# First pair of a Strassen-like FFN product: the last weight sums read elsewhere and made later, tile 3's products moved ahead

## The diff under test

The weight rows of portion j = 3 are loaded into the quarter of `wf_hi` and `wf_lo` that no product of the pairs reads (rows 0 to 3, second half of the columns), once the last direct FFN product is done (s_g2), and no longer into `xn_b` and `form_tok`. Their sums are split after tile 2's forms A22 and S1 and after tile 3's second u, instead of before tile 2's second h2. The first split part of each portion is in `params`, no longer in `form_sum`. Tile 3's first x1 gets its own buffer (in `residual`), so it doesn't wait for `attn(2, 1)`. Tile 3's `s4(3, 0)` goes ahead of `ffn_end(1, 1)`, and TensorE's list has `attn(3, 0)` ahead of `s4(3, 1)`, with `product_1(2)` ahead of `project_pair(2)`. Cut to the core:

```diff
@@ -159,6 +159,8 @@
         combined = stage[:, :, :].rearrange("p a b -> p (a b)").bitcast(F16)\
             .rearrange("p (f s k o) -> p f s k o", f=4, s=2, k=KB // 2)
         again = [xn_b[:, :], form_tok[:, 2:4, :, :].rearrange("p a s l -> p (a s l)").bitcast(F32)]
+        last_again = [w[:, :, :].rearrange("p a b -> p (a b)").bitcast(F32)
+                      .rearrange("p (a b) -> p a b", b=HALF)[:, 0:KB // 2, HALF // 2:HALF] for w in (wf_hi, wf_lo)]
         wg_gap = params[:, 0:KB // 2 * G].rearrange("p (k o) -> p k o", o=G)
         bias_square, lora_top, lora_power, lora_down, lora_up, gate_unscale = (lora_stat[:, k:k + 1] for k in range(6))
 
@@ -168,8 +170,12 @@
         def by_token(buffer, part):
             return buffer.bitcast(F16).rearrange("p (s l) -> p s l", s=2)[:, part, :]
 
-        def x1_part(part, first=False):
-            return (x2[:, 1, :] if first else x1[:, :]).bitcast(F16).rearrange("p (s k t) -> p s k t", s=2, k=KB)[:, part, :, :]
+        def x1_part(part, home):
+            return home.bitcast(F16).rearrange("p (s k t) -> p s k t", s=2, k=KB)[:, part, :, :]
+
+        def x1_home(t, i):
+            homes = {(0, 1): x2[:, 1, :], (FIRST + 1, 0): residual[:, 1, 0, :]}
+            return homes[t, i] if isinstance(t, int) and (t, i) in homes else x1[:, :]
 
...
@@ -184,13 +190,25 @@
         def form_slot(f):
             return {A11: 0, A12: 1, A22: 2, S1: 3, S2: 0, S4: 1, S3: 3}[f]
 
-        def sum_rows(f):
-            return {T1: again[0][:, 0:HALF], T3: again[1][:, 0:HALF], T2: again[1][:, HALF:L],
-                    T4: again[0][:, HALF:L]}[f]
-
-        def sum_tok(f):
-            flat = form_sum[:, :] if f == T1 else forms[:, 3 + f, :]
-            return flat.bitcast(F16)
+        def again_rows(j):
+            return last_again if j == 3 else again
+
+        def again_half(j, a, column):
+            if j == 3:
+                return last_again[a][:, 2 * column:2 * column + 2, :]
+            return again[a][:, column * HALF:(column + 1) * HALF]
+
+        def sum_rows(j, f):
+            return {T1: again_half(j, 0, 0), T3: again_half(j, 1, 0), T2: again_half(j, 1, 1), T4: again_half(j, 0, 1)}[f]
+
+        def sum_tok(j, f):
+            if f == T1:
+                return params[:, HALF:L].bitcast(F16)
+            return forms[:, S2 if f == T4 and j == 3 else 3 + f, :].bitcast(F16)
+
+        def sum_part(j, f, part):
+            flat = sum_tok(j, f)[:, part * HALF:(part + 1) * HALF]
+            return flat.rearrange("p (a b) -> p a b", b=HALF // 2) if j == 3 else flat
 
 
         ps_g1 = ctx.enter_context(nc.psum_tensor("ps_g1", [P, 2, HALF], F32))
@@ -447,15 +465,17 @@
 
             def turn_x1(t, i):
 
-                first = (t, i) == (0, 1)
-                if first:
+                home = x1_home(t, i)
+                if isinstance(t, int) and (t, i) == (0, 1):
                     sp.wait_ge(s_wt, 5)
+                elif isinstance(t, int) and (t, i) == (FIRST + 1, 0):
+                    sp.wait_ge(s_out[0], 64 * FIRST)
                 else:
                     at_least(sp, s_g1, 2 * t + i)
                 sp.wait_ge(s_hi1, 2 * t + i + 1)
-                sp.dma_start_transpose(x1_part(0, first), by_token(x1_tok[:, :], 0)).then_inc(s_x1, 16)
+                sp.dma_start_transpose(x1_part(0, home), by_token(x1_tok[:, :], 0)).then_inc(s_x1, 16)
                 sp.wait_ge(s_lo1, 2 * t + i + 1)
-                sp.dma_start_transpose(x1_part(1, first), by_token(x1_tok[:, :], 1)).then_inc(s_x1, 16)
+                sp.dma_start_transpose(x1_part(1, home), by_token(x1_tok[:, :], 1)).then_inc(s_x1, 16)
 
             def turn_lora(t, i):
 
@@ -496,9 +516,12 @@
 
             def load_again(j):
 
-                at_least(sp, s_sum_lo, 4 * j)
+                if j == 3:
+                    sp.wait_ge(s_g2, 2 * FIRST)
+                else:
+                    at_least(sp, s_sum_lo, 4 * j)
                 for half in range(2):
-                    sp.dma_start(again[half], ffn_rows[j + KB // 2 * half]).then_inc(s_again, 16)
+                    sp.dma_start(again_rows(j)[half], ffn_rows[j + KB // 2 * half]).then_inc(s_again, 16)
 
             def turn_sums(j):
 
...
             def turn_form(t, f, lowered, used):
 
                 sp.wait_ge(s_form_lo, LOWERED * (t - FIRST) + lowered)
                 if isinstance(t, int) and t == FIRST:
                     sp.wait_ge(s_g2, 2 * FIRST - 1 if f <= A12 else 2 * FIRST)
-                    if f > S2:
-                        sp.wait_ge(s_sum_t, 256)
+                    if f >= S2:
+                        sp.wait_ge(s_sum_t, 192 if f == A22 else 256)
                 else:
                     sp.wait_ge(s_product, EACH * (t - FIRST - 1) + used)
                 sp.dma_start_transpose(
@@ -613,14 +636,14 @@
             load_x(4)
             turn_x1(2, 1)
             turn_lora(1, 1)
-            turn_first_forms(2)
             turn_sums(2)
             load_again(3)
+            turn_x1(3, 0)
+            turn_first_forms(2)
             store(1, 1)
-            turn_x1(3, 0)
             turn_x(4)
+            turn_second_forms(2)
             turn_sums(3)
-            turn_second_forms(2)
 
...
@@ -697,7 +720,7 @@
                 for k in ks:
                     for part, ws in ((0, wa_hi), (0, wa_lo), (1, wa_hi)):
                         for o in halves:
-                            mm = pe.matmul(ps[:, o, :], x1_part(part, ps is ps_g2)[:, k, :], ws[:, k, o * HALF:(o + 1) * HALF],
+                            mm = pe.matmul(ps[:, o, :], x1_part(part, x1_home(t, i))[:, k, :], ws[:, k, o * HALF:(o + 1) * HALF],
                                            start=k == 0 and part == 0 and ws is wa_hi,
                                            stop=k == KB - 1 and part == 1)
                 return mm
@@ -837,12 +860,14 @@
             ffn_end(0, 0)
             turn_x(2)
 
-            def step(t, i):
+            def step(t, i, ahead=False):
                 b = before(t, i)
                 s4(*after(t, i))
                 attn(t, i)
                 project(*b)
                 ffn_part(*b, range(KB))
+                if ahead:
+                    s4(t + 1, i)
                 ffn_end(*b)
 
...
+            def pair_step(t):
 
                 s4(t, 1)
-                if ended:
-                    last_lora(t - 2)
+                last_lora(t - 2)
                 attn(t, 0)
                 project_pair(t - 1)
...
@@ -962,10 +986,18 @@
 
             step(1, 0)
             step(1, 1)
-            step(2, 0)
-            s4(3, 0)
+            step(2, 0, ahead=True)
             attn(2, 1)
-            pair_step(3, ended=False)
+            attn(3, 0)
+            s4(3, 1)
+            product_1(2)
+            project_pair(2)
+            product_2(2)
+            product_5(2)
+            product_6(2)
+            s4(4, 0)
+            attn(3, 1)
+            second_products(2)
             with pe.Fori(4, TILES - 1) as t:
                 pair_step(t)
             t = TILES - 1
@@ -1202,10 +1234,12 @@
 
             def high_sums(j):
 
+                if j == 0:
+                    act.wait_ge(s_lbt, 16)
                 for f in (T1, T3, T2, T4):
                     act.wait_ge(s_sum, 4 * j + f + 1)
                     at_least(act, s_sum_t, 64 * j)
-                    act.activation(sum_tok(f)[:, 0:HALF], sum_rows(f), ACT.Copy, scale=scale[:, 1:2])\
+                    act.activation(sum_part(j, f, 0), sum_rows(j, f), ACT.Copy, scale=scale[:, 1:2])\
                         .then_inc(s_sum_hi, 1)
 
             def high_first(t):
@@ -1225,7 +1259,7 @@
                 if f == A22:
                     act.wait_ge(s_xn2, 2 * t + 2)
                     if isinstance(t, int) and t == FIRST:
-                        act.wait_ge(s_sum_lo, 16)
+                        act.wait_ge(s_sum_lo, 12)
                     else:
...
-            def first_half(t, p, waves=True, paired=True):
+            def first_half(t, p, waves=True, paired=True, sums=False):
 
                 square_1(t, 1)
                 rstd_guess(t, 1, stat_1, s_ssq1, s_log1, s_y1, m_eps)
@@ -1279,6 +1313,8 @@
                     high_u(t + 1, 0)
                 if paired:
                     high_form(t - 1, S3, 4)
+                if sums:
+                    high_sums(2)
                 high_first(t)
 
             def second_half(t, p, waves=True, sums=False, x=True):
@@ -1291,14 +1327,14 @@
                     sines(t + 1, 1)
                     if x:
                         split_x(t + 2)
-                if sums:
-                    high_sums(3)
                 square_2(t, 1, p)
                 rstd_guess(t, 1, stat_2, s_ssq2, s_log2, s_y2)
                 if waves:
                     high_u(t + 1, 1)
                 high_form(t, A22, 0)
                 high_form(t, S1, 1)
+                if sums:
+                    high_sums(3)
                 if waves and x:
```

(43 more changed lines are left out.)

## The computation

```python
V = jnp.exp(dtA[:, :, None] * ell)
h = 2.0 * jnp.einsum('chn,hnl->chl', Cc, V).real          # (32, 128, 1024)
h = h + (jnp.einsum('bsi,oi->bso', _layernorm(h), attn_weight) + attn_bias)
z = _layernorm(h)
base_out = jnp.einsum('bsi,oi->bso', z, W) + b
gates = jax.nn.softmax(jnp.einsum('bsi,ei->bse', z, Wr), axis=-1)
proj_r = jnp.einsum('bsi,eri->bser', z, A)
lora_out = jnp.einsum('bser,eor->bseo', proj_r, Bm)
h = h + base_out + jnp.einsum('bse,bseo->bso', gates * 2.0, lora_out)
```

## Baseline

| what | value |
| --- | --- |
| time, median of 3 runs | 795.05 us (794.88 to 796.06) |
| profiled execution: time / span | 793.99 us / 792.2 us |
| TensorE (PE) busy | 735.7 us (93%) |
| VectorE (DVE) / ScalarE (ACT) / GpSimd (POOL) busy | 664.3 / 590.3 / 105.5 us |
| PE busy in 170 to 180, 180 to 190, 190 to 200, 200 to 210 us | 10.00, 1.03, 2.88, 10.00 us |
| granted PE clock there | 1.00, 0.69, 0.50, 0.96 |
| DVE busy there | 9.29, 4.67, 8.42, 8.96 us |
| PE busy in each stretch of 40 us from 240 to 400 us | 40.00 us |

### Its profile

One profiled execution on the slowest core, in us unless ns is written; L12 is line 12 of the kernel. 1 busy time (PEld: TensorE's weight loads), 2 busy tenths in 40 slices (PEclk: granted clock), 3 DMA queues, 4 the chain that ended last, 5 costly groups with the idle time before them and its releaser, 6 DMA issues.

```text
span 792.2 us, 14982 instructions
## 1 busy us (share of the span) xinstructions
PE 735.7 (93%) x5166; PEld 361.5 (46%) x5166; DVE 664.3 (84%) x1228; ACT 590.3 (75%) x979; POOL 105.5 (13%) x94
## 2 busy tenths in 40 slices
PE   2859899991999999999999999999999999999997
PEld 1724444440444444444444444444544444444443
DVE  7899999896889798888888898888888888987453
ACT  6788876875978787978969787879789697875220
POOL 2000033033202010101101020101001010201020
PEclk9988999996999999999999999999999999999999
DMA  7869958777447455544546363555445462636434
GB/s 284 307 117 177 149 123 186 171 114 177 87 68 137 65 127 96 120 89 91 104 86 133 60 143 61 126 96 111 92 90 108 83 139 54 135 69 125 79 79 98
DMA packets 258074, 94.21 MB, mean 119 GB/s; under 512 B 245424, under 2 KB 250416, under 8 KB 257912
## 3 DMA queue, kind: packets, MB, share of 16 engines
q1 hardware_dynamic: 257944, 93.66, 56.5%
q10 hardware_dynamic: 96, 0.13, 0.1%
HBM read 18.26 MB, written 16.78 MB: 44 GB/s over the span
## 4 chain that ended last, share of the span: by engine, by line
PE 75%; DVE 11%; SPq 5%; ACT 3%; DMA 3%; issue 2%; POOL 1%; DVEq 0%; ACTq 0%
PE ps_g L700 34%; PE ps_g L852 23%; PE ps_x L852 9%; PE ps_a L691 5%; PE ps_g L859 1%; PE ps_p L889 1%; SPq L435 1%; DMA forms<-in_L_attn_weight 1%; SPq L418 1%; SPq L511 1%; DVE wa_lo L1679 1%; DVE x_tok L1568 1%; ACT phase L1016 1%; DVE turn L1468 1%; DMA form_tok<-in_L_ffn_W 1%
## 5 line engine op out<-in xcount | busy, mean ns | idle before, releaser
L700 PE MATMUL ps_g<-wa_hi,x 128*128 128x512 f16 x992 | 263.6, 381 | 7.5 <-DMA wa_lo<-residual 6.7
L700 PEld LDWEIGHTS ps_g<-wa_hi,x 128*128 128x128 f16 x992 | 96.2, 98 | 125.4 <-issue 13.5
L700 PE MATMUL ps_g<-wa_lo,x 128*128 128x512 f16 x496 | 149.9, 381 | 0.0
L852 PE MATMUL ps_g<-stage,forms 128*128 128x512 f16 x504 | 113.3, 379 | 0.0
L1048 ACT ACTIVATE junk<-ps_a,stat 128x1024 bf16<-128x1024 f32 x32 | 35.3, 1105 | 67.1 <-DVE stat L1537 67.1
L852 PEld LDWEIGHTS ps_g<-stage,forms 128*128 128x128 f16 x504 | 49.3, 98 | 59.6
L700 PEld LDWEIGHTS ps_g<-wa_lo,x 128*128 128x128 f16 x496 | 48.7, 98 | 59.1 <-issue 1.6
L1912 DVE SCALAR_TENSOR_TENSOR residual<-ps_g,unscale,residual 128x512 f32<-128x512 f32 x84 | 62.6, 746 | 9.2 <-PE ps_g L852 5.5
L1577 DVE SCALAR_TENSOR_TENSOR residual<-ps_g,unscale,h_tok 128x1024 f32<-128x1024 f32 x32 | 41.0, 1282 | 34.6 <-PE ps_g L700 34.5
L852 PE MATMUL ps_g<-wf_hi,forms 128*128 128x512 f16 x224 | 68.8, 379 | 0.9 <-DVE residual L1912 0.9
L1016 ACT ACTIVATE phase<-steps_b,quarter,z_turn 128x256 f32<-128x256 f32 x128 | 66.0, 586 | 0.2
(11 more groups left out here) (273 smaller groups left out, 1337.4 us busy)
## 6 DMA issues: line engine op xcount, KB each, us to landing
out<-residual SPq DMA_DIRECT2D x124, 128.0 KB, 2.2
stage<-in_L_ffn_W SPq DMA_DIRECT2D x8, 512.0 KB, 14.1
x_raw<-in_x SPq DMA_DIRECT2D x38, 64.0 KB
residual<-in_L_attn_weight SPq DMA_DIRECT2D x4, 512.0 KB, 6.9
wf_hi<-in_x SPq DMA_DIRECT2D x1, 2048.0 KB, 8.9
xn_b<-in_L_ffn_W SPq DMA_DIRECT2D x4, 512.0 KB, 3.8
form_tok<-in_L_ffn_W SPq DMA_DIRECT2D x4, 512.0 KB, 5.3
forms<-form_tok SPq DMA_TRANSPOSE x106, 3.2
```

What stands on the lines that cost most here:

```text
L700: mm = pe.matmul(ps[:, o, :], x1_part(part, ps is ps_g2)[:, k, :], ws[:, k, o * HALF:(o + 1) * HALF], start=k == 0 and part == 0 and ws is ...
L852: mm = pe.matmul(bank, form_part(f, part)[:, k, :], weights(w, k), start=start and k == 0 and part == 0 and w == 0, stop=k == KB // 2 - 1 ...
```

## On the chip

New time over old: 0.9959, so close to no change.

| | time, median | beside the kernel before |
| --- | --- | --- |
| before | 795.44 us (794.09 to 796.58, 8 runs) | |
| after | 791.80 us (790.64 to 793.29, 8 runs) | ratio 0.9959, 95% interval 0.9947 to 0.9970 |

The change makes the kernel 3.6 us faster, 0.41%. The profiled execution has a span of 790.1 us (792.2 before).

What follows compares the result with a forecast made beforehand. TensorE was taken to bound the kernel nearly everywhere except a 16.1 us wait; filling it, less a new wait, puts s4(4, 0) at 217 to 218 against 222.09, gaining 4 to 5 us: 790.8 us, 787.5 to 794.0 in 8 of 10 cases.

Steps and rivals of the forecast that it cites:

- The first hole filled: TensorE's 16.1 us wait between tiles 2 and 3: attn(3, 0), 10.5 us, fills it, starting near 183, ending near 193.5.
- s4(3, 0) ahead of the LoRA end: On TensorE before the hole: with this order attn(2, 1) should end near 179.6 us.
- The second wait: TensorE ahead of product_6: VectorE's chain needs 18.9 us, TensorE work beside it about 9, so it waits some 9 us.
- The clock: At product_6 (2.75 us), behind TensorE's wait at 214: perhaps the clock is down again, at a cost of 1.3 us.
- The late sums: Last rows' sums, split later: may hold ScalarE up for tile 3's h and cost up to another microsecond.
- The gain kept to the end: Behind s4(4, 0) TensorE is full before and after the change, so the gain of 4 to 5 us stays.

## Review

### Why the prediction was right, and where a term was mis-sized

The forecast was 790.8 us, with 4 to 5 us less in the part concerned and s4(4, 0) (which makes the first h of tile 4) at 217 to 218 us; 791.8 was measured, 3.6 us less, and s4(4, 0) came at 219.69 instead of 222.03. Of the 2.2 us or so that it came too late, 1.5 are a clock cost set too low, which is told below.

The table is from the traces, one profiled execution each; its times are medians, the first two from one session and the others from a second, in which the kernel before took 794.81. It has the time from the end of attn(2, 1), the attention product of tile 2's second half, to the start of s4(4, 0). The same work stands in between in all kernels, worth 23.2 us at full clock (s4 1.43, attention product 10.47, projections 0.9, four quarter products 10.4). "Slow" is what is left when the waits, the filler and 23.2 are taken away.

| kernel | in all | waits | filler | slow | time |
| --- | --- | --- | --- | --- | --- |
| before | 41.0 us | 16.1 | | 1.7 | 795.4 |
| changed | 39.0 us | 3.0 + 0.9 + 8.95 | | 2.9 | 791.8 |
| changed, TensorE's old order | 35.5 us | 8.6 + 2.35 | | 1.4 | 789.25 |
| changed, second wait filled with matmuls | 36.35 us | 2.9 + 1.0 + 0.2 | 8.8 | 0.2 | 788.0 |
| changed, last sums split early again | 47.2 us | 9.8 + 10.0 | | 4.2 | 800.8 |
| changed, GpSimd's last sum of forms held back | 38.95 us | 3.0 + 9.0 | | 3.8 | 790.8 |

**The main cause.** In the kernel before, VectorE's list had the split of the last weight sums ahead of the product of tile 2's second half, and VectorE took that product only ten microseconds after it was done. Moving that split behind tile 3's second u is what makes the kernel faster: with the split alone put back, the kernel took 800.8 us instead of 791.8. That the change brings only 3.6 us is the doing of VectorE's chain behind tile 3's h (18.6 us from that h until VectorE has taken the first quarter product), which TensorE's new order laid bare, together with the clock: with TensorE's old order alone put back the kernel took 789.25 us.

For more than half of those ten microseconds VectorE did not work but wait. The split itself kept it busy for 4.7 us (1.10, 1.43, 1.43 and 0.75); it was idle for 4.84 us ahead of it and for 0.24 us three times inside.

```profile
185.68 1.10 DVE L1876 SCALAR_TENSOR_TENSOR form_sum<-xn_b,scale,form_sum 128x512 f16<-128x512 f32 x1 [4.84 <-ACT form_sum L1208]
```

The chain that ended last in the kernel before shows what it waited for: the reload of the last weight rows, and then GpSimd, which subtracts them, with ScalarE's first half of the split behind.

```profile
178.19 5.37 DMA form_tok<-in_L_ffn_W
183.62 1.27 POOL xn_b L1402
...
187.98 1.60 POOL xn_b L1402
189.60 0.73 ACT forms L1208
190.39 0.63 issue
191.03 1.30 DVE residual L1577 x2
```

**The first hole filled: right.** The hole is the wait of 16.1 us behind attn(2, 1), into which the attention product of tile 3's first half, attn(3, 0), was moved. The forecast was attn(3, 0) near 183, and the s4(3, 1) behind it done near 195. They came at 183.67 and 195.64. What it waited for was forecast too: the DMA transpose of tile 3's x1, which landed 3.5 us after its issue at 180.14. The DMA engines were full in that stretch (the profile's mean share is 1.12 from 178 to 182 us; the reload of the weight rows was issued at 175.45 and 176.10). That the reload delayed the transpose was forecast, and was not tried; the median of all transposes of this kind in the trace is 3.3 us. Without any delay the start could hardly have come over 0.7 us sooner, as VectorE had read the PSUM banks that attn(3, 0) writes only at 182.97 (181.69 + 1.28).

**s4(3, 0) ahead of the LoRA end: right in size.** The change also puts the s4 of tile 3's first half ahead of the last, waiting step of tile 1's FFN. From the end of tile 1's FFN product to the end of attn(2, 1) it took 14.24 us before and 12.88 after, 1.36 us less; attn(2, 1) was forecast to end 1.4 us earlier. In the profiled execution it ended only 0.35 us earlier (180.68 against 181.03), since all of this stretch had begun 1.0 us later there. TensorE was 1.4 us later at 62 us already, behind a wait for a DMA, and the first weight sums are made only at 105 us; in the other traces of the new code the same point lies between 60.3 and 61.65 us, against 60.63 in the kernel before. So this lateness is not shown to come from the change. With it the spans of the two profiled executions differ by 2.1 us, where the medians differ by 3.6; over the stretch from the end of tile 1's FFN product to s4(4, 0) the traces differ by 3.4 (55.24 and 51.89 us).

**The second wait: right.** TensorE waits again ahead of product_6, the last of the four quarter products, until VectorE has taken the first of them. The forecast was that VectorE still needs 18.9 us from the h of s4(3, 1) to that point, with about 9 us of TensorE work beside it, so TensorE waits some 9 us. VectorE needed 18.64 us, the work was 9.0, and TensorE waited 8.95 (and 0.94 for the transposed sums, which the forecast had not counted). With TensorE's old order put back alone, which has the attention product beside that chain, this wait was 2.35 us and the time 789.25 us. So the new order, taken by itself, costs 2.5 us by the medians and 3.5 in the part of the trace (39.0 against 35.5); what it saves in the first hole (5.6 us) it more than pays back in the second (7.5 us of waits, 1.5 of clock).

**The clock: the mis-sized term.** The prediction gave the half clock in product_6 a cost of 1.3 us. It was 2.8: product_6 took 5.28 us instead of 2.75, and s4(4, 0) 1.73 instead of 1.49. The 1.3 was read from the s4 after the 16.1 us hole (2.75 against 1.43), but that one is short and ends before the clock is back. In the kernel before, the attention product behind it paid too, 10.94 against 10.47, so that hole cost about 1.8 us in all. This explains 0.5 of the 1.5 us by which the term was too small. In the changed kernel the granted clock stayed at half until about 220.2, for 5.7 us after work began again at 214.48; in the kernel before it was back about 3.7 us after 197.12. Why it stayed longer is open, and the cost did not go with the length of the wait: 1.3 us behind the wait of 8.6 with TensorE's old order, and, in the kernel with the sums split early, 2.7 us behind the wait of 9.8 (its attention product took 13.18) and 1.4 behind the one of 10.0. With the wait filled with matmuls of no use the kernel took 788.0 us, and product_6 2.75. The page "TensorE: Matmul & The Clock Gate" of the Trainium skill, section "What's actually happening", gives two levels, 1.2 GHz idle and 2.4 GHz busy; the trace agrees, with the granted clock at 0.50 or 1.00, and matmuls of 512 columns spaced 0.43 us (5.21 / 12) instead of 0.22.

**The late sums: a small cost, another place.** The forecast allowed up to 1 us for ScalarE being held up by the sums. ScalarE did come late (its square of tile 3's h began at 198.18 us, the h was there at 197.0), but behind VectorE's own two m products, so it did not show. What did show is that those products ran beside GpSimd: 1.77 and 1.75 us instead of 0.68. Before, only one of them did. With GpSimd's last sum of forms held back, the second took 0.68 us and the chain was 1.07 us shorter; the median of 790.8 us can't be told from the changed kernel's. The page "SBUF — State Buffer" of the Trainium skill, section "Who interferes with whom", states that a VectorE instruction with two SBUF inputs contends with a GpSimd instruction that reads SBUF; the second of the two m products has two SBUF inputs, and the measured 0.68 against 1.75 us agrees.

**The gain kept to the end: right.** Behind s4(4, 0) TensorE is full in both traces up to 400 us (40.00 us busy of every 40 from 240 us on), so what was won there was kept.

### What to carry to other kernels

Work moved into a hole is taken from somewhere else: ask which chain on another engine ran beside it, and how long TensorE's list now is beside that chain (here 9 us beside 18.6). A job of several microseconds in the in-order list of a slower engine, above all one whose input comes late, should stand behind whatever frees a PSUM bank or starts a chain. Count a wait of TensorE with the slow clock behind it, and take that from the length of the work that runs at half clock, not from the first short instruction group. Take a range for it: here it was 1.3 to 2.8 us behind waits of 8.6 to 16.1 us, in no order.

### What was not expected of the hardware

The clock did not fall the same way after equal waits. In the changed kernel TensorE waited 2.99 us ahead of attn(3, 0) and the granted clock stayed at 1.00. In the kernel with GpSimd's sum held back the wait was 2.97 us, at the same place, and the clock was near half from 184 to 188 us (0.50 from 185 to 187). The windows of that kernel (PE busy, PE loads, DVE, ACT, POOL, granted clock, DMA share, GB/s):

```profile
182.00:184.00 2.00, 0.88 (x5) 0.41 (x6) 1.97 (x4) 2.00 (x3) 1.84 (x3) 1.00 0.88 167
184.00:186.00 2.00, 2.00 (x7) 0.78 (x6) 1.83 (x5) 1.83 (x5) 1.94 (x1) 0.56 1.08 213
186.00:188.00 2.00, 2.00 (x7) 0.72 (x6) 2.00 (x2) 0.63 (x1) 1.99 (x2) 0.59 0.95 234
188.00:190.00 2.00, 2.00 (x12) 0.88 (x10) 2.00 (x2) 0.15 (x1) 1.82 (x1) 1.00 0.36 61
```

It fell after work had begun again. The rows count seven matmuls in 2 us there, and twelve in the last one, at full clock. Behind a third such wait, of 2.87 us, in the kernel with the second wait filled, the clock stayed at 1.00 as well. Why the one wait brought it down and the other did not stays open: each is one profiled execution.
